# The front of a fused mixture-of-experts and stencil kernel: rounds reordered, epsilons moved to GpSimd, three row copies moved to ScalarE

## What was changed

In a round on VectorE the channel statistics now stand before the normalisation, the copy of rows before the scales, and the aggregations before the last two steps of the scales. The two epsilons are added on GpSimd, just before the power. The rows of sequences 0, 6 and 7 are copied by ScalarE, the others by VectorE, those of sequences 1 to 3 inside rounds 9 to 11. TensorE turns sequence 6 before it returns sequence 0, and sequence 7 before it returns sequence 1. New semaphores carry this; their declarations are left out below.

```diff
@@ -388,10 +390,11 @@
         STYLE = 5
         CHUNK = 8
         HELD = 6
+        BY_SCALAR = (0, NB - 2, NB - 1)
 
         def rows_taken(b):
 
-            return (htok_ok, b + 1)
+            return (htok_act, BY_SCALAR.index(b) + 1) if b in BY_SCALAR else (htok_ok, b)
 
         def rows_bank(b):
             return (6, 2, 0)[b % 3]
@@ -537,6 +540,13 @@
                                           bias=aff_b[:, b, k:k + 1], scale=aff_a[:, b, k:k + 1])
                 last.then_inc(ht_ok, 1)
 
+            def rows(b):
+
+                at = rows_bank(b)
+                act.wait_ge(back_t, b + 1)
+                act.activation(h_tok[:, 2 * b:2 * b + 2, 0:KD * P + E], psum[:, at:at + 2, 0:KD * P + E],
+                               ACT.Copy).then_inc(htok_act, 1)
+
             act.wait_ge(sty_in, 32)
             front(0)
             for n in range(STYLE - 1):
@@ -558,9 +568,13 @@
             styled(1)
             front(6)
             styled(2)
+            rows(0)
             front(7)
             for b in range(3, NB):
                 styled(b)
+
+            for b in BY_SCALAR[1:]:
+                rows(b)
 
             act.wait_ge(gap_ok, 1)
             act.activation(e2[:, :], gap[:, :], ACT.Exp).then_inc(e2_ok, 1)
@@ -733,10 +747,16 @@
             for i in range(NB + 3):
                 if i < NB:
                     pool.wait_ge(var1_ok, i + 1)
+                    pool.tensor_scalar(var1[:, 2 * i:2 * i + 2], mv1[:, 2 * i:2 * i + 2, 1], 1e-5, None,
+                                       ALU.add).then_inc(eps1_ok, 1)
+                    pool.wait_ge(eps1_ok, i + 1)
                     pool.tensor_tensor(rs1[:, 2 * i:2 * i + 2], var1[:, 2 * i:2 * i + 2], half[:, 0:2],
                                        ALU.pow).then_inc(rs1_ok, 1)
                 if i >= 3:
                     pool.wait_ge(var2_ok, i - 2)
+                    pool.tensor_scalar(var2[:, i - 3, :], mv2[:, i - 3, :, 1], 1e-8, None,
+                                       ALU.add).then_inc(eps2_ok, 1)
+                    pool.wait_ge(eps2_ok, i - 2)
                     pool.tensor_tensor(rs2[:, i - 3, :], var2[:, i - 3, :], half[:, 0:KD],
                                        ALU.pow).then_inc(rs2_ok, 1)
             for c in range(TOPK):
@@ -895,12 +915,11 @@
             forward(3)
             forward(4)
             forward(5)
+            forward(6)
             pe.wait_ge(eye_ok, 1)
             back(0)
-            forward(6)
-            back(1)
             forward(7)
-            for b in range(2, NB):
+            for b in range(1, NB):
                 back(b)
 
             pe.wait_ge(m_ok, 1)
@@ -1080,6 +1099,12 @@
                         dve.wait_ge(x_in[i // 2], 16)
                     for j in range(2 * i, 2 * i + 2):
                         last = dve.bn_stats(st1[:, j, :], x_sb[:, j, :])
+                if do_chan:
+                    dve.wait_ge(pre_ok, chan + 1)
+                    for k in range(KD):
+                        last = dve.bn_stats(st2[:, chan, k, :], h_pre[:, k, T * chan:T * chan + T])
+                if do_tok or do_chan:
+                    chained(last)
                 b = i - 1
                 if tokens and 0 <= b < NB:
                     dve.wait_ge(rs1_ok, b + 1)
@@ -1089,32 +1114,26 @@
                         norm = dve.tensor_scalar(z[:, j % 4, :], x_sb[:, j, :], mv1[:, j, 0:1], rs1[:, j:j + 1],
                                                  ALU.subtract, ALU.mult)
                     norm.then_inc(z_ok, 1)
+                if i - NB in range(1, NB):
+                    rows(i - NB)
                 if do_aff:
                     dve.wait_ge(rs2_ok, b1)
-                    last = dve.tensor_tensor(aff_a[:, b0:b1, :], rs2[:, b0:b1, :],
-                                             gam[:, :, b0:b1].rearrange("p k b -> p b k"), ALU.mult)
-                if do_chan:
-                    dve.wait_ge(pre_ok, chan + 1)
-                    for k in range(KD):
-                        last = dve.bn_stats(st2[:, chan, k, :], h_pre[:, k, T * chan:T * chan + T])
-                if not (do_tok or do_aff or do_chan):
-                    return
-                link(last)
+                    dve.tensor_tensor(aff_a[:, b0:b1, :], rs2[:, b0:b1, :],
+                                      gam[:, :, b0:b1].rearrange("p k b -> p b k"), ALU.mult).then_inc(aff_a_ok, b1 - b0)
+                dve.wait_ge(chain, steps[0])
                 if do_tok:
                     for j in range(2 * i, 2 * i + 2):
                         last = dve.bn_aggr(mv1[:, j, :], st1[:, j, :])
-                if do_aff:
-                    last = dve.tensor_tensor(aff_m[:, b0:b1, :], mv2[:, b0:b1, :, 0], aff_a[:, b0:b1, :], ALU.mult)
+                    last.then_inc(var1_ok, 1)
                 if do_chan:
                     for k in range(KD):
                         last = dve.bn_aggr(mv2[:, chan, k, :], st2[:, chan, k, :])
-                link(last)
-                if do_tok:
-                    dve.tensor_scalar(var1[:, 2 * i:2 * i + 2], mv1[:, 2 * i:2 * i + 2, 1], 1e-5, None,
-                                      ALU.add).then_inc(var1_ok, 1)
-                if do_chan:
-                    dve.tensor_scalar(var2[:, chan, :], mv2[:, chan, :, 1], 1e-8, None, ALU.add).then_inc(var2_ok, 1)
+                    last.then_inc(var2_ok, 1)
                 if do_aff:
+                    dve.wait_ge(aff_a_ok, b1)
+                    dve.tensor_tensor(aff_m[:, b0:b1, :], mv2[:, b0:b1, :, 0], aff_a[:, b0:b1, :],
+                                      ALU.mult).then_inc(aff_m_ok, b1 - b0)
+                    dve.wait_ge(aff_m_ok, b1)
                     dve.tensor_tensor(aff_b[:, b0:b1, :], sty[:, KD:2 * KD, b0:b1].rearrange("p k b -> p b k"),
                                       aff_m[:, b0:b1, :], ALU.subtract).then_inc(aff_ok, b1 - b0)
 
@@ -1122,8 +1141,8 @@
 
                 dve.wait_ge(back_t, b + 1)
                 at = rows_bank(b)
-                link(dve.tensor_copy(h_tok[:, 2 * b:2 * b + 2, 0:KD * P + E], psum[:, at:at + 2, 0:KD * P + E]))
-                dve.sem_inc(htok_ok, 1)
+                dve.tensor_copy(h_tok[:, 2 * b:2 * b + 2, 0:KD * P + E],
+                                psum[:, at:at + 2, 0:KD * P + E]).then_inc(htok_ok, 1)
 
             for i in range(NB + 4):
                 if i == 2:
@@ -1152,10 +1171,10 @@
                     dve.memset(m_bf[:, NJ, :], 0.0)
                     dve.tensor_copy(before_bf[:, :], cst[:, C_BEFORE:C_BEFORE + P])
                 front(i, tokens=(i != HELD))
-                if i >= NB:
-                    rows(i - NB)
-            for b in range(4, NB):
+            for b in range(4, NB - 2):
                 rows(b)
+            dve.wait_ge(htok_ok, NB - len(BY_SCALAR))
+            dve.wait_ge(htok_act, len(BY_SCALAR))
 
 
             lg = h_tok[:, :, P:P + E]
```

More of the change, by code:

```diff
@@ L304, in moe_then_stencil @@
         var2_ok = sem("var2_ok")
+        eps1_ok, eps2_ok = sem("eps1_ok"), sem("eps2_ok")
         rs2_ok = sem("rs2_ok")
-        aff_ok, ht_ok = sem("aff_ok"), sem("ht_ok")
+        aff_ok, aff_m_ok, ht_ok = sem("aff_ok"), sem("aff_m_ok"), sem("ht_ok")
+        aff_a_ok = sem("aff_a_ok")
         eye_ok, iota_ok = sem("eye_ok"), sem("iota_ok")
         back_t = sem("back_t")
-        htok_ok = sem("htok_ok")
+        htok_ok, htok_act = sem("htok_ok"), sem("htok_act")
         hrows_out = sem("hrows_out")
```

## The computation

```python
mu = x.mean(-1, keepdims=True); var = x.var(-1, keepdims=True)
h = (x - mu) * jax.lax.rsqrt(var + 1e-05) * ln_g + ln_b
m_t = h.mean(1, keepdims=True); v_t = h.var(1, keepdims=True)
h_norm = (h - m_t) * jax.lax.rsqrt(v_t + 1e-08)
...
h = h_norm * gamma[:, None, :] + beta[:, None, :]
probs = jax.nn.softmax(h.reshape(-1, D) @ router_w, axis=-1)
gates, idx = jax.lax.top_k(probs, TOPK)
...
# 8 experts, D=256, FF=1024, two for each token; then y is added to x, and the stencil layer follows
```

## Baseline

| | us |
|---|---|
| median of 3 runs (364.42 to 364.64) | 364.43 |
| the profiled execution | 364.12 |
| its span | 362.5 |
| first normalisation (z) starts | 6.68 |
| last copy of rows starts | 37.60 |
| first gather is issued on GpSimd | 56.14 |

### One profiled run, no edit

The page is one execution under the profiler, slowest core; times in us unless marked ns, Lnnn a source line. Parts: engine busy times, 40 slices in busy tenths (PEclk is TensorE's granted clock), DMA queues, the critical chain, the costliest instruction groups (busy, mean ns, idle before and its releaser), DMA issues.

```text
span 362.5 us, 6537 instructions
## 1 busy us (share of the span) xinstructions
PE 305.4 (84%) x1961; PEld 264.6 (73%) x1961; DVE 297.7 (82%) x539; ACT 251.1 (69%) x462; POOL 151.8 (42%) x118
## 2 busy tenths in 40 slices
PE   1758221899999999999999999999999986089996
PEld 1648220899999999999999999999999975034342
DVE  4998883778889889898888988998888882599993
ACT  2669104696998899699699879969969851297112
POOL 1445424134345445544533544554353314076440
PEclk9999655799999999999999999999999999589999
DMA  7903408976677787867766778676773400886413
GB/s 275 374 2 89 144 8 305 368 267 213 215 239 271 267 275 239 279 196 249 277 211 233 263 279 269 242 253 192 240 284 86 132 4 29 264 249 127 112 60 117
DMA packets 49811, 74.29 MB, mean 205 GB/s; under 512 B 3325, under 2 KB 40575, under 8 KB 49664
## 3 DMA queue, kind: packets, MB, share of 16 engines
q1 hardware_dynamic: 45056, 62.13, 51.9%
q0 software_dynamic: 4368, 11.54, 10.5%
q10 hardware_dynamic: 368, 0.39, 0.3%
HBM read 63.56 MB, written 9.31 MB: 201 GB/s over the span
## 4 chain that ended last, share of the span: by engine, by line
PE 68%; DVE 17%; issue 5%; DMA 5%; POOL 2%; ACT 1%; SPq 0%; DVEq 0%; POOLq 0%
PE psum L964 23%; PE psum L991 19%; PE psum L993 10%; PE psum L1017 6%; PE psum L957 5%; PE psum L933 2%; PE psum L959 2%; PE psum L986 2%; DMA raw_b<-in_L_cond_exp_w_dram 2%; DVE st L1099 1%; DVE z L1089 1%; DMA t_y<-y_rows 1%; POOL rs L736 1%; DMA x_sb<-in_x_dram 1%; DVE h_tok L1125 1%
## 5 line engine op out<-in xcount | busy, mean ns | idle before, releaser
L766 POOL DMA_INDIRECT gathered<-h_rows,src_cur x40 | 62.1, 1552 | 119.8 <-DVE src_cur L1271 105.9
L991 PE MATMUL psum<-w_split,hid 128*128 128x512 f32 x296 | 107.1, 404 | 1.5 <-DVE y_sb L1323 1.5
L964 PE MATMUL psum<-slot_h,w_split 128*128 128x256 f32 x768 | 96.4, 286 | 2.6 <-DVE slot_h L1288 2.6
L964 PEld LDWEIGHTS psum<-slot_h,w_split 128*128 128x128 f32 x768 | 94.5, 193 | 3.8 <-issue 3.1
L993 PE MATMUL psum<-w_split,hid 128*128 128x256 f32 x296 | 83.1, 281 | 0.0
L1282 DVE TENSOR_TENSOR w_split<-raw_b,w_split 128x2048 fp32r<-128x2048 f32 x23 | 52.7, 2292 | 22.3 <-ACT w_split L580 22.3
L991 PEld LDWEIGHTS psum<-w_split,hid 128*128 128x128 f32 x296 | 55.6, 188 | 14.3 <-issue 1.7
L612 ACT ACTIVATE hid<-relu 128x512 fp32r<-128x512 f32 (+1 forms) x92 | 51.1, 592 | 15.8 <-DVE relu L1294 15.8
L779 POOL DMA_INDIRECT y_rows<-y_sb,dst_cur x39 | 48.7, 1249 | 28.8 <-issue 11.6
L603 ACT ACTIVATE relu<-psum,b_cur 128x256 f32<-128x256 f32 x128 | 53.6, 490 | 6.5 <-PE psum L964 4.4
L1276 DVE TENSOR_TENSOR w_split<-raw_a,w_split 128x2048 fp32r<-128x2048 f32 x23 | 52.6, 2285 | 6.1 <-DMA gathered<-h_rows,src_cur 5.1
(11 more groups left out here) (174 smaller groups left out, 403.3 us busy)
## 6 DMA issues: line engine op xcount, KB each, us to landing
raw_a<-in_L_cond_exp_w_dram SPq DMA_DIRECT2D x23, 1024.0 KB, 6.0
raw_b<-in_L_cond_exp_w_dram SPq DMA_DIRECT2D x23, 1024.0 KB, 5.6
t_y<-y_rows SPq DMA_DIRECT2D x6, 512.0 KB, 8.2
x_sb<-in_x_dram SPq DMA_DIRECT2D x4, 512.0 KB, 7.2
h_rows<-h_tok SPq DMA_DIRECT2D x16, 128.0 KB, 2.2
x_sb<-t_y POOLq DMA_DIRECT2D x4, 512.0 KB, 4.7
out_dram<-t_out SPq DMA_DIRECT2D x3, 512.0 KB, 2.9
b_all<-in_L_cond_exp_b_dram SPq DMA_DIRECT2D x1, 1024.0 KB, 10.0
```

Of the source, the lines that this page charges most:

```text
L766: pool.indirect_dma_start(out=gathered[:, par, t, :], out_offset=None, in_=h_rows, in_offset=bass.IndirectOffsetOnAxis(ap=src_cur[:, par, ...
L964: last = pe.matmul(banks[bank][:, ST * (blk % 2):ST * (blk % 2) + rows], w_split[:, 0, par, w, at:at + P], slot_h[:, par, h, k, 0:rows], s ...
L991: pe.matmul(out.rearrange("p (w d) -> p w d", w=2), hid[:, par, 0, blk, P * t:P * t + P], w_split[:, 1, par, :, D * blk:D * blk + D], star ...
```

## Timing with the edit

Run time stayed within half a per cent, down by 0.41%.

The changed kernel takes 363.05 us (median of 15 executions, 362.23 to 363.82), the kernel before 364.43 us (median of 15, 363.81 to 366.02). The ratio is 0.9959, with a 95% interval of 0.9949 to 0.9969: it is faster by about 1.4 us. The profiled execution took 362.23 us with a span of 360.6, against 364.12 and 362.5 before.

The account below looks back on a forecast made before the run. The prediction took the front's latency chain into the routing as the bound: last scales near 33.0 us, then styling, return and copy, reduction near 36.4 instead of 38.46, 2.0 us passed on one for one: 362.4 us, range 361.2 to 364.0.

Parts of the forecast that it names:

- a shift of the front's end passes to the end one for one: TensorE's main loop hangs on the routing chain, so an earlier first reduction over the logits shortens the kernel equally.
- The front itself: Statistics to returning, ahead of the routing: first reduction over the logits starts near 36.4 instead of 38.46 us, 2.0 gained.
- The last scales: End of the front's rounds: the last scales, which ended at 34.28 us, end near 33.0 us.
- styling, return and copy: Behind the last scales: one styling of about 1.0 us, one return, and one copy on ScalarE at about 0.75 us.
- Additions off VectorE are worth about 1.2 us: VectorE's rounds: epsilon additions removed, about 0.2 us a round over some seven rounds on its chain, 1.2 us.
- both statistics passes to hide behind: GpSimd's power in each round can now run behind both of VectorE's statistics passes; no separate size given.
- Turn 6 comes about 2 us earlier: ScalarE waited 2.20 us for the seventh turn, behind a return; turned ahead, it comes about 2 us earlier.
- VectorE's queue of five copies goes: End of the front: VectorE's five copies, ending about 0.8 us later than the return required, go.
- VectorE's wait for return 1: Return of sequence 1 waits for the eighth turn, so VectorE waits about 1 us in its copy of rows 1.
- GpSimd's load: Both kinds of addition and power on GpSimd: about 2 us a round, under VectorE's 2.6 to 2.8.
- The strongest case for slower: Return 1 behind turn eight, VectorE's in-order copies and single ScalarE's chain end 1.5 us later: 365.9 us; slower 0.05.

## Looking back

### Why the prediction was right in direction and range, and where it missed

I predicted 362.4 us (361.2 to 364.0), 2.0 us faster; it became 363.05, 1.4 us faster. The main cause of the outcome is that the routing starts earlier, by 2.38 us in the traced execution (36.08 instead of 38.46 us), because VectorE's rounds and its tail in the front got shorter: a late round takes 1.74 us instead of 2.21, and one copy on ScalarE stands at the end in place of five on VectorE. With the changed kernel delayed by 2.3 us ahead of the routing the gain was gone (365.36 us against 364.66 of the kernel before in the same set). With only the order of the rounds and the additions on GpSimd kept, 2.06 of the 2.38 us stayed.

**The step that failed: that a shift of the front's end passes to the end one for one.** In the traced pair the gain was 2.42 us where the first gather is issued, 1.82 where the gathers have landed, 1.53 at the first matmul of layer 2, and 1.9 at the end of the span. So 0.5 us of it was lost. The medians stand only 1.4 us apart, and the other 0.5 us need not be a loss behind the front: the traced execution of the changed kernel is the fastest of its 15. TensorE's instructions in the front are slow at first (421 ns for one matmul of a turn) and fast later (273 ns), and when that changes differs from trace to trace. With extra matmuls behind the front, and the same instructions up to there, the changed kernel's front ended at 36.72 us and not at 36.08: TensorE became fast at 28.3 us instead of 26.9, and turn 7 and return 1 lie on the path. The old order of rounds does not hang on that pace: four kernels with it ended their front at 38.41 to 38.52 us, with TensorE fast from 27.7 to 29.5 us. How much the front gains in the median execution no trace tells.
- 0.6 us went in the landing of the first gathers: 5.59 us instead of 4.99. With the changed kernel delayed by 2.3 us, so that its gathers ran at the same time after launch as those of before, they still took 5.61 us, and the kernel 0.14% (-0.04 to 0.33) more than before. With 16 extra additions on GpSimd in the kernel before, they took 4.82. What goes with the long landings in all eleven traces of this study is a transfer of instructions between issue and landing: without one 4.77 to 4.99 us, with one or two 5.17 to 5.82. The Trainium skill, "Runtime: NRT & Kernel Launch", Instruction fetch mechanics, says that each engine's instructions are refilled block by block over a DMA queue of their own while it executes, at a cost it calls mostly hidden. The traces agree that such transfers exist and fall into this stretch in eight programs and not in three others. That they delay the gathers fits all eleven traces, one of each program, but no run moved a fetch alone, so it is argued and not shown.
- 0.3 us went, in this pair of traces, with TensorE's clock. It fell to 0.50 at 39.8 us before and at 37.2 in the changed kernel, when TensorE had done its last return, and rose at 67.1 us before and at 67.9 in the changed kernel, although the gathers landed 1.8 us earlier. So more of the first layers ran at 1.2 GHz. One stretch of each kernel, before and then changed (us, busy time of each engine, granted clock; the last three numbers are the clock, the DMA share and GB/s):

```profile
67.00:68.00 1.00, 1.00 (x10) 1.00 (x10) 0.00 (x0) 1.00 (x1) 0.84 (x1) 0.93 1.09 348
```

```profile
67.00:68.00 1.00, 1.00 (x7) 1.00 (x6) 1.00 (x1) 0.75 (x3) 0.00 (x0) 0.54 1.05 397
```

Landing to layer 2 took 17.69 us with the clock's rise 8.6 us behind the landing, 17.40 with 6.0 (before), and 17.31 with 6.4 in the delayed kernel. Nine traces agree on that price: up to 6.6 us the stretch does not grow, and at 9.3 us it is 18.04. That the clock rises late in the changed kernel as such is not shown. The mean granted clock of one and the same kernel differs between executions, from 0.938 to 0.948 in the changed kernel and from 0.938 to 0.953 in the kernel before; the traced execution of the changed kernel has 0.938, that of the kernel before 0.948, so a low one stands against a high one. In the 15 executions of the changed kernel the seven with 0.938 or 0.939 are not the slower ones (median 362.80 us, the other eight 363.17). In 71 of the kernel before they are: 365.5 us in the median of the twelve with 0.938 or 0.939, 364.6 in that of the others. This mean covers the later dip of the clock, between the layers, as well. The Trainium skill, "TensorE: Matmul & The Clock Gate", Part 1, says that the check behind the clock runs freely and does not start with the kernel. The traces agree in so far as the rise came at 67.1 to 69.9 us in nine kernels and 6.0 to 9.3 us behind the landing, at no fixed distance, and TensorE's pace in the front changed at 26.8 to 29.5 us; no run here shows the check itself. The attempt to measure the clock alone, with 20 extra matmuls, came out unclear: it made no kernel faster.

**The front itself: 2.0 us forecast, 2.38 in the traced execution (1.7 in the one with the late pace), with its parts shared out differently.**
- The last scales were forecast to end near 33.0 us, and ended at 32.97. Behind them styling, return and copy were put at about 3.4 us in sum and took 3.1; ScalarE's copy took 0.60 us, not 0.75.
- "Additions off VectorE are worth about 1.2 us": with them put back alone the reduction came 1.09 us later, up to 0.4 of it from TensorE's later pace in that trace, so the size was about right. But it holds in the new order only. With the additions moved alone, in the old order, the front did not get shorter (38.52 against 38.46 us), the kernel took 0.20% (0.05 to 0.35) more, and VectorE's waits for GpSimd rose by 3.6 us. In the old order z stands right behind one pass of statistics of 0.75 us, too short for an addition and a power; the prediction named the new shelter ("both statistics passes to hide behind") in passing, and it is the condition for the gain.
- "Turn 6 comes about 2 us earlier": it came out of PSUM 1.72 us earlier, at 25.35 instead of 27.07. What that is worth hangs on another part: undone alone, it cost 1.11 us of the front; undone together with the copies on ScalarE, nothing beyond those (36.40 against 36.44 us). In device time neither could be seen (363.18 and 363.20 us against 363.05).
- "VectorE's queue of five copies goes": with all eight copies back on VectorE, but those of sequences 0 to 3 inside the rounds ahead of the scales, the reduction came only 0.36 us later. So the engine that copies hardly matters; that the place does is left as the likely rest, since no run moved the place alone.
- VectorE's wait for return 1 was forecast at about 1 us and measured 0.68, and 1.36 in the execution with the late pace. A wait of 1.49 us for ScalarE's first channels, in the round at 14.5 us, was not forecast; it took what the first rounds had saved.
- GpSimd's load was put at about 2 us a round and is 2.2: its small addition takes 226 to 251 ns, not 142, which is the length of another instruction, an iota of 128x16. From 16.13 us to 18.34 it worked without a pause, and the next z waited 0.37 us for it:

```profile
16.13 0.22 POOL L750 TENSOR_SCALAR var<-mv 128x2 f32<-128x2 f32 x1 [1.80 <-DVE mv L1126]
16.43 0.71 POOL L753 TENSOR_TENSOR rs<-var,half 128x2 f32<-128x2 f32 x1
17.11 0.22 POOL L757 TENSOR_SCALAR var<-mv 128x2 f32<-128x2 f32 x1
17.42 0.92 POOL L760 TENSOR_TENSOR rs<-var,half 128x2 f32<-128x2 f32 x1
18.34 0.22 POOL L750 TENSOR_SCALAR var<-mv 128x2 f32<-128x2 f32 x1
```

The strongest case for slower, that in-order copies and the single ScalarE would lose more than the additions save, did not come: ScalarE ended its last styling at 34.1 us, 1.6 earlier than before (35.66).

### What to carry to other kernels

Work moved to a helper engine pays only if its longer answer has something to hide behind: move the addition and reorder the round in one change, and look at the waits for the helper. When a front of latency gets shorter, do not book the gain to the end one for one; follow it along milestones (end of the front, issue, landing, first matmul, last scatter), as a trace before and one after show in a few rows where it stays. Compare the traced executions with the medians first: here the fastest of 15 was traced, and 0.5 of the 1.9 us between the traces is not in the medians. Look whether equal instructions of an engine on the path take equal time in both traces: a change of TensorE's pace, 1.4 us earlier or later, moved the end of the front by 0.64 us with no change of the program there. And undo parts both alone and in pairs: turning sequences 6 and 7 early was worth 0 or 1.11 us of the front, depending on who copies the rows.

### What the runs showed of the hardware that was not expected

- The landing of two indirect gathers, under weight loads that fill the DMA queues, differed by 0.2 to 1.0 us between programs that are alike at that point (4.77 to 4.99 us against 5.17 to 5.82), and by at most 0.22 between the three kernels without a fetch in the stretch. Where the fetch of instructions falls is the one thing found that sorts them.
- TensorE's pace in the front changed from 421 to 273 ns for a matmul of a turn (128 x 128) and from 434 to 279 ns for one of a return (128 x 136), at 26.8 to 29.5 us in eleven traces, where the profile shows a granted clock of 1.00 on both sides. The four matmuls of a slow turn last 1.11 us, as long as four of that shape at a granted clock of 0.50.
- A VectorE instruction seems to have been held up by an iota on GpSimd, in one trace. With 16 extra additions on GpSimd the iota of 4.17 us ran until 43.99, and a VectorE instruction on 128 x 16 values took 1.76 us, until 44.02; in the kernel before, where the iota was over by then, it took 0.17:

```profile
39.82 4.17 POOL L732 IOTA row_of<- 128x4096 f16 x1
...
42.26 1.76 DVE L1192 TENSOR_SCALAR den<-e 128x16 f32<-128x16 f32 x1 [0.28 <-ACT e L569]
```

  Its neighbours from 39.84 to 41.81 us ran at their usual length beside the same iota, so it is not the iota's presence alone. The step behind these on VectorE, which takes the counts from PSUM, started at 44.55 us instead of 43.33, and that covers the 1.17 us by which that kernel's gathers were late. The Trainium skill, "GPSIMD Engine Reference", Key points, says that GpSimd shares its SBUF interfaces with VectorE, in contention with some kinds of VectorE instruction; the trace agrees that one instruction stalls while others do not.
- With 20 extra matmuls in the kernel before, TensorE's clock stayed at 1.00 from 36 to 72 us and then fell again at about 72.8 us, behind an idle time of 1.99 us, to 0.50. Extra matmuls bought a clock of 1.00 for the ranking, the permutation and the start of the first layers, and the kernel gained nothing that could be measured (364.31 against 364.75 us, ratio 0.9990, 0.9972 to 1.0008).
